# Constant-row loads spread between expert fetches, and new piece orders in three stages

## The diff under test

Twelve loads of constant rows into K2, Q2, K3 and Q3 stood on SyncE ahead of the fetch of expert 2's tokens. They now follow the fetches of experts 2 to 7, two after each. Besides, the lists of all engines in the first, second and third stage have their pieces in a new order; no piece is added or dropped. The diff is cut: VectorE's and GpSimd's lists of the first stage and SyncE's lists are shown; the lists of TensorE and ScalarE, and of the other stages, change in the same way, a piece moving mostly by a few places.

```diff
--- before.py
+++ after.py
@@ -95,26 +95,25 @@
 ORDER0 = sequences({
     "DVE": """
-        l0a_s l0a_n l0a_s l0a_n l0a_s l0_kv l0a_n l0_sc0 l0_sc1 l0_st l0a_s l0_kv l0a_n l0_sc0 l0a_s l0_sc1 l0_pj l0f_s l0_st l0a_n l0a_s l0_kv
-        l0_sc0 l0f_n l0_sc1 l0_st l0_kv l0_pj l0f_s l0a_n l0t_r l0a_s l0f_n l0t_m l0t_w l0_sc0 l0t_c l0t_i l0t_r l0_pj l0_sc1 l0_st l0f_s l0_kv
-        l0f_n l0t_m l0t_w l0_sc0 l0t_c l0t_i l0_st l0_sc1 l0_kv l0_pj l0a_n l0t_r l0f_s l0_sc0 l0f_n l0a_s l0t_m l0t_w l0t_r l0a_n l0t_c l0_sc1
-        l0_st l0_kv l0t_i l0_pj l0f_s l0_sc0 l0_st l0f_n l0_sc1 l0t_m l0_pj l0t_w l0t_c l0t_i l0t_r l0f_s l0t_m l0t_w l0_kv l0_sc0 l0f_n l0_sc1
-        l0_st l0t_c l0t_r l0_pj l0t_i l0t_m l0t_w l0f_s l0t_c l0t_i l0f_n l0_pj l0f_s l0t_r l0t_m l0t_w l0f_n l0t_c l0t_i l0t_r l0t_m l0t_w l0t_c
-        l0t_i
+        l0a_s l0a_n l0a_s l0a_n l0_kv l0a_s l0_sc1 l0a_n l0_sc0 l0_st l0a_s l0a_n l0_kv l0_sc0 l0_sc1 l0_pj l0a_s l0f_s l0_st l0f_n l0_sc0 l0_kv
+        l0a_n l0a_s l0_sc1 l0_st l0_pj l0t_r l0_kv l0f_s l0t_m l0t_w l0f_n l0a_n l0a_s l0_sc0 l0_pj l0_sc1 l0t_r l0t_c l0t_i l0_st l0_kv l0f_s l0t_m
+        l0a_n l0f_n l0t_w l0_sc0 l0_st l0t_c l0_sc1 l0t_i l0_pj l0_kv l0f_s l0a_s l0t_r l0_sc0 l0f_n l0t_m l0t_w l0t_c l0t_r l0t_i l0t_m l0_sc1
+        l0_st l0_pj l0_kv l0t_c l0f_s l0a_n l0t_w l0f_n l0_sc0 l0_st l0_sc1 l0_pj l0t_i l0t_r l0f_s l0_kv l0t_m l0_sc0 l0t_c l0_st l0f_n l0t_w l0t_i
+        l0_sc1 l0_pj l0t_r l0f_s l0t_m l0t_w l0f_n l0t_c l0t_i l0_pj l0t_r l0t_m l0f_s l0t_w l0f_n l0t_c l0t_i l0t_r l0t_m l0t_w l0t_c l0t_i
     """,
...
     "POOL": """
-        l0a_s l0a_n l0a_s*3 l0a_n*2 l0a_s l0f_s l0a_s l0f_s l0a_n l0a_s l0t_x l0f_s l0a_n l0t_x l0f_s l0a_s l0a_n*3 l0t_x l0f_s l0t_x l0f_s l0t_x
-        l0f_s l0t_x l0f_s l0t_x*2
+        l0a_s*4 l0a_n*2 l0f_s l0a_s*2 l0f_s l0a_s l0a_n*2 l0t_x l0f_s l0t_x l0f_s l0a_n*2 l0t_x l0a_s l0a_n l0f_s l0t_x l0f_s l0t_x l0a_n l0f_s
+        l0t_x l0f_s l0t_x*2
     """,
@@ -155,120 +154,120 @@
 ORDER1 = sequences({
...
     "SP": """
-        g0_f*9 f2 l1_get g0_f l1_get g0_f*2 l1_get g0_f*2 l1_get g0_f*3 l1_get g0_f*2 l1_get*2 w1*2 l1_get w1*14
+        g0_f*7 f2 g0_f l1_get g0_f*2 l1_get g0_f*2 l1_get g0_f*4 l1_get g0_f l1_get g0_f*2 l1_get*3 w1*16
     """,
 ORDER2 = sequences({
...
     "SP": """
-        l2_get*3 l2_p2 l2_get l2_n2 l2_p2 l3_p2 l2_n2 l2_p2 l2_get l3_n2 l3_p2 l2_n2 l2_p2 l2_get l3_n2 l3_p2 l2_get l2_n2 l2_p2 l3_n2 l3_p2 l2_get
-        l2_n2 l2_p2 l3_n2 l3_p2 l2_n2 l2_p2 l3_n2 l3_p2 l2_n2 l2_p2 l3_n2 l3_p2 l2_n2 l3_n2 l3_p2 l3_n2
+        l2_get*3 l2_p2 l2_get l2_n2 l2_p2 l3_p2 l2_get l2_n2 l2_p2 l3_n2 l3_p2 l2_n2 l2_get l2_p2 l3_n2 l3_p2 l2_n2 l2_p2 l3_n2 l2_get l3_p2 l2_n2
+        l2_p2 l3_n2 l2_get l3_p2 l2_n2 l2_p2 l3_n2 l3_p2 l2_n2 l2_p2 l3_n2 l3_p2 l2_n2 l3_n2 l3_p2 l3_n2
     """,
...
@@ -2327,11 +2326,12 @@
             m_fetch(0)
             m_fetch(1)
             S.dma_start(b2v, inp["l1_b2"]).then_inc(sem["b2_in"], 16)
-            for n in range(2):
-                for tile, name in [(K2, "l2_krows"), (Q2, "l2_qrows")] + [(K3[i], "l3_krows") for i in range(2)] + [(Q3[i], "l3_qrows") for i in range(2)]:
-                    S.dma_start(tile[6 + n:128:8, :, :].rearrange("p s t -> p (s t)").bitcast(U16), inp[name][n, :, :]).then_inc(sem["rows_in"], 16)
+            rows = [(tile, name, n) for n in range(2) for tile, name in
+                    [(K2, "l2_krows"), (Q2, "l2_qrows")] + [(K3[i], "l3_krows") for i in range(2)] + [(Q3[i], "l3_qrows") for i in range(2)]]
             for x in range(2, NEXP):
                 m_fetch(x)
+                for tile, name, n in rows[2 * x - 4:2 * x - 2]:
+                    S.dma_start(tile[6 + n:128:8, :, :].rearrange("p s t -> p (s t)").bitcast(U16), inp[name][n, :, :]).then_inc(sem["rows_in"], 16)
             e.wait_ge(sem["rows_in"], 192)
             barrier()
             for name, b in ORDER2["SP"]:
```

More of the change, by code:

```diff
@@ L97 @@
     "PE": """
[L98 to L101, removed]
+        l0a_n l0_q l0_kv l0a_n l0_sc1 l0_sc0 l0_q l0_st l0a_n l0_kv l0_sc0 l0_o l0_sc1 l0_pj l0_q l0_st l0a_n l0_kv l0_sc0 l0_o l0_sc1 l0f_n l0_st
@@ L102 @@
+        l0t_r l0_pj l0_kv l0_q l0a_n l0_o l0f_n l0_sc0 l0_pj l0_sc1 l0t_r l0_st l0t_c l0_kv l0_q l0a_n l0_o l0_sc0 l0f_n l0_st l0t_c l0_sc1 l0_q
+        l0_pj l0_kv l0t_r l0_sc0 l0_o l0f_n l0a_n l0t_c l0t_r l0_sc1 l0_st l0_pj l0_kv l0t_c l0_q l0_o l0a_n l0_sc0 l0_st l0f_n l0_sc1 l0_q l0_pj
+        l0t_r l0_kv l0_sc0 l0_st l0t_c l0_o l0_sc1 l0f_n l0_pj l0t_r l0_o l0t_c l0f_n l0_pj l0t_r l0t_c l0f_n l0t_r l0t_c
     """,
     "DVE": """
-        l0a_s l0a_n l0a_s l0a_n l0a_s l0_kv l0a_n l0_sc0 l0_sc1 l0_st l0a_s l0_kv l0a_n l0_sc0 l0a_s l0_sc1 l0_pj l0f_s l0_st l0a_n l0a_s l0_kv
@@ L110 @@
+        l0_sc1 l0_pj l0t_r l0f_s l0t_m l0t_w l0f_n l0t_c l0t_i l0_pj l0t_r l0t_m l0f_s l0t_w l0f_n l0t_c l0t_i l0t_r l0t_m l0t_w l0t_c l0t_i
     """,
     "ACT": """
[L112 to L113 removed]
+        l0a_n l0_q l0a_n l0_q l0a_n l0_o l0_q l0a_n l0_o l0f_n l0t_r l0_q l0a_n l0f_n l0_o l0a_n l0t_r l0_q l0_o l0f_n l0_q l0t_r l0_o l0f_n l0a_n
@@ L114 @@
+        l0t_r l0_q l0_o l0a_n l0f_n l0_q l0t_r l0_o l0f_n l0t_r l0_o l0f_n l0t_r l0f_n l0t_r
     """,
     "POOL": """
-        l0a_s l0a_n l0a_s*3 l0a_n*2 l0a_s l0f_s l0a_s l0f_s l0a_n l0a_s l0t_x l0f_s l0a_n l0t_x l0f_s l0a_s l0a_n*3 l0t_x l0f_s l0t_x l0f_s l0t_x
-        l0f_s l0t_x l0f_s l0t_x*2
+        l0a_s*4 l0a_n*2 l0f_s l0a_s*2 l0f_s l0a_s l0a_n*2 l0t_x l0f_s l0t_x l0f_s l0a_n*2 l0t_x l0a_s l0a_n l0f_s l0t_x l0f_s l0t_x l0a_n l0f_s
+        l0t_x l0f_s l0t_x*2
     """,
@@ L162 @@
-        l1_kv l1_tr l1t_r l1_pj l1t_c l1a_n l1_q l1_st l1_kv l1_o l1f_n l1_tr l1t_r l1_pj l1_st l1t_c l1a_n l1_o l1_kv l1_tr l1f_n l1_pj l1t_r l1_q
-        l1t_c l1_st l1_o l1_tr l1f_n l1_pj l1t_r l1t_c l1f_n l1t_r l1t_c
+        g0_t*2 g0_up g0_t g0_up g0_d g0_up g0_t g0_d g0_t g0_up g0_d g0_up g0_d g0_t*2 g0_d g0_up*2 g0_t g0_d g0_up g0_d g0_t*2 g0_d l1a_n g0_up
+        l1_q l1_kv g0_d g0_t g0_up g0_t g0_up g0_d l1_st l1a_n g0_up g0_d l1_o l1_kv l1_q l1_tr g0_t g0_d l1_pj l1a_n l1_st g0_up g0_t l1_o l1_q
@@ new lines @@
+        g0_t g0_d l1f_n g0_up l1_kv l1t_r l1_tr g0_t l1a_n l1_pj l1t_c g0_up l1_kv g0_d l1_st l1_q l1_o l1f_n g0_d l1t_r l1_tr g0_up l1_st g0_t
+        l1_pj g0_t l1t_c l1a_n g0_d l1_q g0_up g0_t l1_o l1_kv l1f_n g0_d l1t_r l1_tr g0_up l1_pj g0_up l1t_c g0_d l1a_n l1_st l1_kv l1f_n g0_d
+        l1t_r l1_o l1_q l1_tr l1t_c l1_pj l1a_n l1_st l1_q l1_o l1_kv l1f_n l1_tr l1_pj l1t_r l1_st l1t_c l1a_n l1_o l1_kv l1f_n l1_tr l1t_r l1_pj
+        l1t_c l1_q l1_st l1_o l1_tr l1f_n l1_pj l1t_r l1t_c l1f_n l1t_r l1t_c
@@ L170 @@
-        l1_st l1a_s l1t_c l1t_e l1_o g0_d l1t_i l1_kv l1t_r l1_qf l1t_m l1_pj l1t_w l1_kf l1f_s l1t_c l1t_e l1t_i l1_st l1_add l1_kv l1_o l1a_s
-        l1_kf l1t_r l1_qf l1t_m l1_pj l1_st l1f_s l1t_c l1t_w l1t_e l1_o l1_kv l1t_i l1_kf l1t_r l1_pj l1t_m l1t_w l1f_s l1t_c l1_qf l1t_e l1_st
-        l1t_i l1_o l1_pj l1f_s l1t_r l1t_m l1t_w l1t_c l1t_e l1t_i l1t_r l1t_m l1t_w l1t_c l1t_e l1t_i
+        g0_up*2 g0_d g0_up g0_d g0_up g0_d g0_up g0_d*2 g0_up f2_on g0_up g0_d l1_add l1a_s g0_up g0_d*2 g0_up l1_kv l1_add g0_d l1a_s g0_up l1_kf
@@ new lines @@
+        g0_up l1_st l1_add l1_qf l1a_s g0_d g0_up l1_o g0_d l1_kv l1_kf l1_pj g0_d l1f_s l1_qf l1_st g0_up l1_o l1_add l1a_s g0_d l1_qf g0_up l1_kv
+        l1t_r l1t_m l1t_w l1_pj l1t_c l1f_s l1_kf l1t_e g0_up l1_kv l1_add l1_st g0_d l1a_s l1_o l1_qf l1_kf l1t_r l1t_i l1t_m l1t_w g0_up l1_st
+        g0_d l1_pj l1t_e l1t_c l1f_s l1t_i g0_d l1_qf g0_up l1_o l1_add l1_kv l1a_s l1t_r g0_d l1_kf l1t_m l1t_w g0_up l1_pj l1t_e l1f_s g0_up l1t_c
+        g0_d l1_add l1_st l1a_s l1_kv l1t_i g0_d l1t_r l1_o l1t_m l1t_w l1t_c l1_kf l1_pj l1t_e l1f_s l1_qf l1_st l1t_i l1_add l1_o l1_kv l1a_s
@@ L173 @@
+        l1_qf l1_pj l1_kf l1t_r l1f_s l1t_m l1t_w l1_st l1t_c l1t_e l1_o l1_kv l1t_i l1t_r l1_kf l1t_m l1t_w l1_pj l1t_c l1t_e l1f_s l1_st l1_qf
+        l1t_i l1_o l1_pj l1f_s l1t_r l1t_m l1t_w l1t_e l1t_c l1t_i l1t_r l1t_m l1t_w l1t_c l1t_e l1t_i
     """,
     "ACT": """
-        g0_t*2 g0_up g0_t g0_up g0_d g0_up g0_t*2 g0_d g0_up g0_d g0_up g0_d g0_t*2 g0_d g0_up*2 g0_t g0_d g0_up g0_d g0_t l1a_y g0_d l1a_n g0_t
-        g0_up l1_ke g0_t g0_d l1_q g0_up l1_qe g0_t g0_up l1a_y g0_d l1a_n g0_up g0_d l1a_y l1_q l1_qe l1_tr l1_ke l1a_n g0_d g0_t g0_up g0_t l1f_y
@@ L177 @@
[L177 to L180, removed]
+        g0_t*2 g0_up*2 g0_t g0_d g0_up g0_t*2 g0_d g0_up g0_d g0_up g0_d g0_t*2 g0_d g0_up*2 g0_t g0_d g0_up g0_d g0_t l1a_y g0_d l1a_n g0_up g0_t
@@ new lines @@
+        g0_d l1_q l1_qe g0_t g0_up l1_ke g0_t g0_up l1a_y l1a_n g0_d g0_up g0_d l1a_y l1_q l1_tr l1_ke l1_qe g0_t g0_d l1a_n g0_up g0_t l1f_y l1_q
+        l1_qe g0_d l1f_n g0_t g0_up l1a_y l1_tr l1a_n l1t_w l1_ke g0_up l1f_y g0_d l1_ke g0_t l1_q l1_qe l1f_n l1_tr l1a_y g0_up g0_d g0_t*2 l1t_w
```

(51 more changed lines are left out.)

87 lines of the change are left out of this document (26 added, 61 removed).

## The computation

```python
x = x + _L0_attn_ref(_layernorm(x), ...)   # causal, no softmax: where(mask, q k^T, 0) v
x = x + _L0_ffn_ref(_layernorm(x), ...)    # 4 groups x 2 experts, best group, silu(gate) * up
x = x + _L1_attn_ref(_layernorm(x), ...)   # linear attention, elu + 1
x = x + _L1_ffn_ref(_layernorm(x), ...)    # 8 experts, top 1, capacity 512 tokens each
x = x + _L2_attn_ref(_layernorm(x), ...)   # softmax within a window of +-32
x = x + _L2_ffn_ref(_layernorm(x), ...)    # silu(gate) * up, 384 hidden
x = x + _L3_attn_ref(_layernorm(x), ...)   # latent k and v, rope, causal by pages of 32
x = x + _L3_ffn_ref(_layernorm(x), ...)    # 8 experts, top 1, gelu
```

## The kernel as it stood

| | us |
|---|---|
| Time, median of 3 runs | 1290.85 (1290.51 to 1291.11) |
| Profiled execution: its time, its span | 1288.4, 1286.5 |
| Mean granted TensorE clock | 0.948 |
| Busy: TensorE, VectorE, ScalarE, GpSimd | 1064.6, 840.1, 552.3, 447.0 |

### Profiler output for the unedited kernel

How to read it: one execution, slowest core, us unless ns; L and a number is a source line. 1 busy time by engine, 2 the same in 40 slices (tenths; PEclk the granted TensorE clock), 3 DMA queues, 4 the chain that set the end, 5 groups by cost and what they waited for, 6 DMA issues and landing times.

```text
span 1286.5 us, 39128 instructions
## 1 busy us (share of the span) xinstructions
PE 1064.6 (83%) x16755; PEld 774.1 (60%) x16755; DVE 840.1 (65%) x2425; ACT 552.3 (43%) x993; POOL 447.0 (35%) x538
## 2 busy tenths in 40 slices
...
GB/s 368 208 199 219 171 56 185 198 150 84 90 148 46 119 44 88 46 28 89 24 55 62 70 61 63 48 29 70 56 61 62 60 16 5 58 12 60 212 203 92
DMA packets 85167, 126.05 MB, mean 98 GB/s; under 512 B 14465, under 2 KB 66050, under 8 KB 84578
## 3 DMA queue, kind: packets, MB, share of 16 engines
...
## 4 chain that ended last, share of the span: by engine, by line
PE 38%; DVE 26%; DMA 8%; issue 8%; ACT 7%; SPq 6%; POOL 5%; PEldq 1%; ACTq 0%; DVEq 0%; PEld 0%; POOLq 0%
DVE mx L1715 6%; SPq L2239 3%; PE ps L1059 3%; ACT MW L1999 2%; PE ps L1026 2%; DVE bst L1138 2%; PE ps L884 2%; PE ps L869 2%; POOL xs L2137 2%; PE ps L614 2%; PE ps L791 1%; DMA K<-spm 1%; PE ps L1090 1%; SPq L2361 1%; PE ps L966 1%
## 5 line engine op out<-in xcount | busy, mean ns | idle before, releaser
L1715 DVE TENSOR_REDUCE mx<-ps 128x2 f32<-128x1024 f32 (+3 forms) x176 | 192.9, 1123 | 55.4 <-PE ps L1026 54.3
L1999 ACT ACTIVATE MW<-ps 128x1024 f32<-128x1024 f32 x160 | 154.7, 1032 | 85.6 <-PE ps L1043 85.5
L2137 POOL DMA_INDIRECT xs<-xr,sidu x96 | 96.4, 1005 | 173.8 <-DVE sidu L1297 140.0
L2080 POOL TENSOR_SCALAR rst<-bmv 128x4 f32<-128x4 f32 x64 | 15.3, 239 | 245.6 <-DVE bmv L1141 244.7
L1059 PE MATMUL ps<-MW,Vp 128*18 128x128 f32 x2560 | 87.7, 279 | 2.0 <-ACT MW L1999 2.0
L1026 PE MATMUL ps<-K,Q 64*128 64x512 bf16 (+3 forms) x512 | 64.8, 309 | 24.5 <-DMA K<-spm 11.4
L2163 POOL DMA_INDIRECT out_dram<-qf,toku x39 | 60.8, 1558 | 33.8 <-DVE toku L1771 25.3
L1059 PEld LDWEIGHTS ps<-MW,Vp 128*18 128x18 f32 x2560 | 64.5, 99 | 12.1 <-issue 4.1
L1986 ACT ACTIVATE MW<-ps 128x1024 f32<-128x1024 f32 x64 | 62.2, 1027 | 16.8 <-PE ps L952 16.7
L1043 PE MATMUL ps<-Q,K 64*128 64x128 bf16 x1280 | 55.3, 221 | 16.4 <-ACT MW L1999 5.2
L1706 DVE TENSOR_REDUCE mx<-ps 128x8 f32<-128x768 f32 x64 | 58.3, 950 | 10.9 <-PE ps L929 10.7
...
...
## 6 DMA issues: line engine op xcount, KB each, us to landing
...
```

Of the source, the lines that this page charges most:

```text
L1715: V.tensor_reduce(out=mx[1][:, :, s0:s0 + ns, t], in_=p.rearrange("p (e n) -> p e n", e=2)[:, :, 0:ns * nk].rearrange("p e (s k) -> p e s ...
L1999: A.activation(P3[k % 2][:, 1024 * half:1024 * half + 1024], p, ACT.Exp).then_inc(drained[u], 1)
L2137: G.indirect_dma_start(out=xs[L], out_offset=bass.IndirectOffsetOnAxis(ap=sidu[:, 4 * b + t:4 * b + t + 1], axis=0), in_=src[:, t, :], in_ ...
```

## Timing with the edit

Run time went down by 1.6%.

| | before | after |
|---|---|---|
| Median, first set of runs | 1292.15 us (10 runs) | 1271.55 us (9 runs, 1268.16 to 1279.3) |
| Ratio after to before | | 0.9841, 95% interval 0.9812 to 0.9871 |
| Median, a later set | 1292.85 us (17 runs) | 1272.94 us (6 runs) |
| Ratio there | | 0.9862, 95% interval 0.9820 to 0.9903 |

A forecast was written before the change was run, and what follows sets the result against it. TensorE was taken to set the pace at the start of layer 1's expert stage, the part that could be priced. 1290.85 us less 7.6 (loads) and 3 (first stage's tail) gave about 1280 us, range 1268 to 1291.

The forecast's parts named there:

- The loads' place gives 7.6 us: Start of layer 1's expert stage: moving the loads behind the fetches removes 6.25 us TensorE idling plus slow restart, about 7.6 us.
- The restart is slow: Layer 1's experts, after TensorE's wait: eight matmuls take 4.36 us, 0.92 over undisturbed; four transposes take 1.12 against 0.66.
- The tokens land late because they stand behind the loads on the DMA engines too: Layer 1's expert 2: fetch leaves at 423.61, lands at 429.26 behind the loads; without them, landing by about 423.
- The first stage's tail gives 2 to 4 us: First stage: VectorE computes batch 4's slot numbers ahead of a projection and routing piece, freeing GpSimd earlier; 2 to 4 us.
- The second and third stage's orders are worth plus or minus 6 us together: Second and third stages: the new orders could not be priced and were taken as plus or minus 6 us together.
- The strongest way to the slower side: Third stage, eight batches: 2 us more waiting per batch costs 16 us, giving about 1299 us; slower had chance 0.11.

## Looking back

### Why the prediction was right, and where a step of it was not

The main cause of the outcome is the place of twelve loads of constant rows in SyncE's program. They stood ahead of the fetch of expert 2's tokens, SyncE spent 7.7 us on issuing them (415.92 to 423.61), and TensorE ran out of work for 6.25 us in the profile before. With those loads alone moved behind the fetches the kernel took 0.9929 times its time before (0.9903 to 0.9955), 9.2 us less, against 20.6 us for the whole change; with them alone put back ahead, the changed kernel's gain fell to 12.5 us (0.9903, 0.9870 to 0.9936). The second largest part is the second stage's new order: that stage took 221.3 to 222.6 us in the four kernels with the new lists and 225.9 to 228.3 in the six with the old.

- *The loads' place gives 7.6 us: 6.25 of waiting, the rest a slow restart.* The mechanism was right. With the loads put behind the third fetch the wait was gone, and with all twelve in one block behind it the stage still took 72.65 us for 80.4 on average with the loads ahead, so it was mainly their place and not their traffic, which cost 1.23 us of waiting one fetch later. The size was a little low: the expert stage shortened by 8.8 us on average. The sum took wait and restart from one profile, which had the shortest such stage of the six with the loads ahead, 78.9 us for up to 81.3. In the one with 81.3 the eight matmuls after the wait took 5.84 us, not 4.36.
- *The restart is slow.* Right. In the kernel with only the second stage's lists new, where the loads still stand ahead, the windows view gives a granted clock (the column ahead of the last two) of 0.50, the 1.2 GHz level, right after the wait, and an average of 0.70 in the 4 us that follow:

```profile
417.00:424.50 7.50, 0.54 (x2) 0.00 (x0) 0.00 (x0) 1.45 (x3) 0.00 (x0) 0.71 0.97 187
424.50:428.00 3.50, 3.41 (x7) 1.92 (x8) 0.76 (x2) 0.00 (x0) 0.00 (x0) 0.50 0.09 11
428.00:432.00 4.00, 4.00 (x12) 2.01 (x11) 0.00 (x0) 1.68 (x3) 0.00 (x0) 0.70 0.23 64
432.00:440.00 8.00, 8.00 (x51) 6.09 (x51) 1.61 (x4) 3.08 (x6) 3.83 (x4) 1.00 0.22 62
```

- *The tokens land late because they stand behind the loads on the DMA engines too.* Right as a size: with the loads ahead, this third fetch took 5.6 to 6.8 us from issue to landing in six traces, and the first fetch of the stage 2.94 us in the profile before. The larger part is that it left late, at 423.61 where about 419 was possible. The Trainium skill ("DMA: Bandwidth & Descriptors", Queues, rings and completion order) says that each DMA engine takes the descriptors of a ring in order; a late fetch behind twelve loads in SyncE's queue fits that, though no run here tells ring order from shared bandwidth. With the block of twelve behind the third fetch, the fetch that followed the block was in use 3.9 us after it left, so standing behind the loads did not cost the same each time.
- *The first stage's tail gives 2 to 4 us, since VectorE's new order makes batch 4's slot numbers ahead of a projection and a routing piece.* The size may fit, 3.2 us by the stages' means, but only some 1.5 us between profiles of a like granted clock; the ranges overlap, and with that stage's lists alone the kernel took 1.0002 times its time before (0.9971 to 1.0033), so it is not clear of noise. The cause named was wrong. With that one piece moved alone, batch 4's scatter began 147.7 us into the stage, within the 144.6 to 148.4 us of the old lists (136.0 to 139.5 with all the new ones), and the stage, 180.9 us, did not shorten. The step that failed is the choice of the pieces: the two that it blamed cost 0.6 us (the slot numbers began to be written 1.3 us after VectorE read TensorE's count, instead of 1.9). What stood in the way came earlier in VectorE's own list: between the input that it writes for that count and its reading of the count it had six other pieces, 11.5 us, in which it was busy without a wait. With all the new lists it has one, and takes 2.6 us. TensorE's count came earlier too, 1.3 us after its input instead of 8.9, but with the old list it was done 2.4 us before VectorE read it. Of the 10.5 us by which the scatter begins earlier in the changed kernel's profile than in that of the kernel with the one piece moved, 6.8 had been gained before the count's input was written and 3.8 after it. This is read from the traces; no run moved these pieces by themselves.
- *The second and third stage's orders are worth plus or minus 6 us together.* By the means the bound did not quite hold: 5.4 + 1.6 = 7.0 us faster. The sum took them as zero, and that, with the low 7.6 for the loads, is why 1280 was too high. The missing term is the second stage, where four of TensorE's waits for VectorE (for xp in the experts, rt and tmpA in the attention, spm in the routing) fell from 7.8 to 1.3 us in all when its lists alone were exchanged, while its other waits stayed at 22.4 and 22.5. Whether the third stage gained at all is open: with its lists alone the kernel took 1.0001 times its time before (0.9968 to 1.0034). Open too is whether the orders pay more together: changed one stage at a time their ratios multiply to 0.998, and all together, without the moved loads, they gave 0.9903 (0.9870 to 0.9936).
- *The strongest way to the slower side, 2 us of new waiting per batch in the third stage,* did not come: 692.4 us on average for 694.1.

The time of 1271.55 us lies in the range of 1268 to 1291, near its low end, since the forecast counted 10.6 us of gain where there were about 19. That it still lies inside is owed to the width left for the unpriced orders, not to a step that priced them.
